# Two convolution layers over 16 images: other gates for the row loads, another place for three row buffers and two inverse transforms

**Profiler page.** How to read it: one execution, slowest core, us unless ns; L and a number is a source line. 1 busy time by engine, 2 the same in 40 slices (tenths; PEclk the granted TensorE clock), 3 DMA queues, 4 the chain that set the end, 5 groups by cost and what they waited for, 6 DMA issues and landing times.

```text
span 3535.5 us, 100423 instructions
## 1 busy us (share of the span) xinstructions
PE 2824.3 (80%) x40520; PEld 1775.0 (50%) x40520; DVE 2897.7 (82%) x5744; ACT 2132.8 (60%) x2593; POOL 1652.0 (47%) x648
## 2 busy tenths in 40 slices
PE   3767767743338999898898999889889989899897
PEld 3766666642213545545454554545455454545545
DVE  7999999945459788988889798887979888888875
ACT  5888888858726555555455555545555554555544
POOL 4777777730044444444444444434444443444533
PEclk9777677775569999999999999999999999999998
DMA  6666666636571728355372826436282644628154
GB/s 197 203 201 203 197 199 200 208 62 129 119 128 29 161 51 186 71 129 119 81 168 44 187 66 134 112 89 151 61 187 52 148 109 92 137 63 192 42 128 97
DMA packets 491724, 453.34 MB, mean 128 GB/s; under 512 B 45141, under 2 KB 488917, under 8 KB 491222
## 3 DMA queue, kind: packets, MB, share of 16 engines
q1 hardware_dynamic: 491222, 446.36, 52.8%
HBM read 294.73 MB, written 142.61 MB: 124 GB/s over the span
## 4 chain that ended last, share of the span: by engine, by line
issue 30%; POOL 23%; PE 8%; DVE 7%; ACT 1%; DMA 1%; SPq 0%; POOLq 0%; ACTq 0%; DVEq 0%
POOL im_win L873 23%; PE ps L1156 5%; DVE im_mid L1000 3%; DVE im_x L985 1%; DVE im_bs L992 1%; PE ps L1137 1%; PE ps L1129 1%; PE ps L1121 1%; DMA im_x<-in_x_dram 1%; PE ps L1172 0%; DVE im_gi L971 0%; ACT im_win L917 0%; DVE im_xe L985 0%; POOLq L872 0%; ACT im_hn L914 0%
## 5 line engine op out<-in xcount | busy, mean ns | idle before, releaser
L873 POOL TENSOR_TENSOR im_win<-im_hn,im_win 128x1024 f16<-128x1024 f32 (+1 forms) x512 | 1101.6, 2154 | 1405.5 <-ACT im_win L917 1396.9
L1156 PE MATMUL ps<-im_mid,im_lw 128*32 128x512 f16 x9792 | 1092.6, 382 | 175.1 <-DVE im_mid L1000 140.3
L1000 DVE COPY im_mid<-im_win 64x2080 f16<-64x2080 f16 (+2 forms) x1152 | 935.9, 822 | 195.9 <-POOL im_win L873 187.8
L1156 PE MATMUL ps<-im_win,im_lw 128*32 128x512 f16 x9216 | 1085.3, 396 | 0.0
L1156 PEld LDWEIGHTS ps<-im_mid,im_lw 128*32 128x32 f16 x9792 | 667.5, 99 | 585.6 <-DVE im_mid L1000 170.4
L258 POOL TENSOR_TENSOR sp_lo<-sp_xt,sp_hi 128x2048 f16<-128x2048 f32 x128 | 522.1, 4079 | 225.6 <-DVE sp_hi L411 187.6
L917 ACT CAST im_win<-im_hn 128x1024 f16<-128x1024 f32 (+1 forms) x512 | 536.9, 1049 | 16.2
L908 ACT ACTIVATE im_hn<-im_x,im_scc 128x1024 f32<-128x1024 f32 x192 | 238.7, 1243 | 500.3 <-PE ps L1137 360.1
L985 DVE SCALAR_TENSOR_TENSOR im_x<-ps,im_q,im_x 128x1024 f32<-128x1024 f32 x384 | 492.7, 1283 | 54.7 <-PE ps L1156 43.5
L1156 PEld LDWEIGHTS ps<-im_win,im_lw 128*32 128x32 f16 x9216 | 467.2, 100 | 3.3
L1137 PE MATMUL ps<-im_win,im_lw 128*64 128x512 f16 x1536 | 436.8, 393 | 9.1 <-DVE im_mid L1000 9.1
(11 more groups left out here) (128 smaller groups left out, 3663.5 us busy)
## 6 DMA issues: line engine op xcount, KB each, us to landing
sp_xt<-in_x_dram SPq DMA_DIRECT2D x128, 1024.0 KB, 5.9
im_x<-in_x_dram SPq DMA_DIRECT2D x384, 256.0 KB, 5.2
out_dram<-im_x SPq DMA_DIRECT2D x384, 256.0 KB, 4.5
im_xe<-in_x_dram SPq DMA_DIRECT2D x128, 256.0 KB, 5.3
out_dram<-im_xe SPq DMA_DIRECT2D x128, 256.0 KB, 3.9
modes<-sp_xi SPq DMA_DIRECT2D x256, 32.0 KB, 4.2
modes_scratch<-mx_g SPq DMA_DIRECT2D x16, 512.0 KB, 8.4
im_gm<-modes_scratch SPq DMA_DIRECT2D x32, 256.0 KB, 6.4
```

The lines of the kernel that those rows point to most:

```text
L873: nc.gpsimd.tensor_tensor(win[a][:, 1, g0:g0 + GC, X0:X0 + W + 1 - a], hn[h][:, :, 0:W + 1 - a], win[a][:, 0, g0:g0 + GC, X0:X0 + W + 1 - ...
L1000: last = nc.vector.tensor_copy(to, of)
L1156: last = nc.tensor.matmul(ps[32 * j:32 * j + 32, bank, W * at:W * (at + count)], lw1[:, wl, j, dx, :], rhs, start=(dx == wl == xl == at == 0),
```

**Timings so far.**

| what | before |
|---|---|
| median of 3 runs | 3538.06 us |
| profiled execution, its own time | 3537.35 us |
| its span | 3535.5 us |
| busy: TensorE, VectorE, ScalarE, GpSimd | 80%, 82%, 60%, 47% of the span |
| same, from 1934 to 2090 us (156 us, one image) | 139.8, 130.0, 85.3, 67.8 us |
| granted TensorE clock in that stretch (1 is full) | 0.96 |
| from one image's statistics to the next one's | 154.4 us (first at 1133.4, 16th at 3448.9) |
| one inverse unit: on TensorE, on VectorE (two pieces) | 1.91 us, 2.46 us |

**Computes.**

```python
# layer 0
x = x + L0(gn(x))     # gn: 16 groups of 2 channels, mean and variance over a group's whole image
# L0(v) = conv1x1(concat(v, dh(v), dw(v))) + bias        dh, dw: differences to the next row, next column
#         + irfft2(32 + 32 rows, 32 columns of modes of rfft2(v), mixed over channels by w1, w2)
# layer 1
x = x + conv3x3(gn(x), weight, padding 1) + bias
```

**Change tried.**

- **Loads.** SyncE loads rows 6 and 7 (of 8 pairs of chunks) of an image at the start of its layer 0, the last when TensorE has finished 6 chunks (`pace`); then the next image's first two pairs when TensorE has finished 8 and 11 chunks; after these comes the load of the modes. The next image's pairs 2 to 5 are loaded right behind the store of the same rows.
- **Row buffers.** Chunks 4 to 6 of the next image are normalised and split after layer 1's chunk 15, where before they stood between its chunks 12 to 15.
- **Inverses.** Two of the four inverse units come before layer 1's first chunk, the others after its chunks 4 and 9 (before: after 2, 5, 8 and 11). Both small matmuls of the statistics stand behind the same piece of layer 0.

```diff
--- before.py
+++ after.py
@@ -65,7 +65,8 @@
 NP = 3
 IP = 4
 EC = 4
-INV = (2, 5, 8, 11)
+INV = (-1, -1, 4, 9)
+INV_HI = (1, 2, 7, 12)
 
 
 
@@ -782,11 +783,9 @@
         def made(a, b, k):
 
             if a == 1:
-                c = 16 + k if is_(b, B - 1) else 20 + k + max(0, k - 12)
-            elif k >= EC + RING - 1 or is_(b, 0):
-                c = k
+                c = 16 + k if is_(b, B - 1) else 20 + k
             else:
-                c = k - 16 if k < EC else 2 * k - 7
+                c = k - 16 if k < EC and not is_(b, 0) else k
             return 32 * b + c, c % 2
 
         def skews(a, k):
@@ -820,9 +819,9 @@
             def load(b, par, m):
 
                 if m < 2:
+
                     wait(sp, xe_in[m], 64 * b)
                     step_over()
-                    wait(sp, o_st[m], 64 * (4 * (b - 2) + 1))
                 else:
                     wait(sp, x_in[m % 2], 64 * (3 * b + (m - 2) // 2))
                     step_over()
@@ -836,9 +835,18 @@
                     sp.dma_start(rows(out, b, m)[r], place(par, 2 * m, 2, slice(32 * r, 32 * r + 32))
                                  ).then_inc(o_st[m % 2], 16)
 
+            def pace(b, k):
+                sp.wait_ge(conv[0], 2 * NC * b + 2 * k)
+                step_over()
+
             def body(b, par, more, inverts):
 
-                load(b, par, NC // 2 - 1)
+                load(b, par, 6)
+                pace(b, 6)
+                load(b, par, 7)
+                for m in range(2 if more else 0):
+                    pace(b, 8 + 3 * m)
+                    load(b + 1, 1 - par, m)
                 if inverts:
                     sp.wait_ge(inv_ps, IP * (b + 2))
                     load_modes(sp, b + 2)
@@ -847,19 +855,15 @@
                 sp.dma_start(mid[0][0:32, :, 0:1, :], win[0][96:128, :, GR - 1:GR, :]).then_inc(below0, 16)
                 for m in range(NC // 2):
                     store(b, par, m)
-                    if inverts and m in (1, 2):
-                        load(b + 2, par, m - 1)
-                    if more and m > 2:
-                        load(b + 1, 1 - par, m - 1)
-
-            load(0, 0, 2)
-            load(0, 0, 3)
+                    if more and 2 <= m < 6:
+                        load(b + 1, 1 - par, m)
+
+            for m in range(2, 4):
+                load(0, 0, m)
             sp.wait_ge(inv_ps, IP)
             load_modes(sp, 1)
-            for m in range(4, 7):
+            for m in range(4, 6):
                 load(0, 0, m)
-            for m in range(2):
-                load(1, 1, m)
             turns(sp, body)
             for i in range(2):
                 sp.wait_ge(o_st[i], 64 * 4 * B)
@@ -882,8 +886,9 @@
                         low(0, b + 1, k)
                 for k in range(NC):
                     low(1, b, k)
-                    if more and 12 <= k < 15:
-                        low(0, b + 1, k - 8)
+                if more:
+                    for k in range(EC, EC + RING - 1):
+                        low(0, b + 1, k)
 
             for k in range(EC + RING - 1):
                 low(0, 0, k)
@@ -943,10 +948,11 @@
                 act.wait_ge(norm_out, b + 1)
                 for k in range(NC):
                     produce(1, b, k, par)
-                    if inverts and k - 3 in INV:
-                        invert(b + 2, INV.index(k - 3), par)
-                    if more and 12 <= k < 15:
-                        produce(0, b + 1, k - 8, 1 - par)
+                    if inverts and k in INV_HI:
+                        invert(b + 2, INV_HI.index(k), par)
+                if more:
+                    for k in range(EC, EC + RING - 1):
+                        produce(0, b + 1, k, 1 - par)
 
             scales(0, 0)
             for i in range(IP):
@@ -1057,6 +1063,8 @@
                     if more and k + 1 < EC - 1:
                         evacuate(0, b + 1, k + 1, 1 - par)
                     skew(1, b, k)
+                    if inverts and k:
+                        invert(b + 2, k - 1, par)
                 for k in range(NC):
                     evacuate(1, b, k, par)
                     if k + RING - 1 == NC - 1:
@@ -1184,11 +1192,15 @@
                     layer0(b, p, par)
                 for p in range(2 * EC - 2 if more else 0):
                     layer0(b + 1, p, 1 - par)
-                    if p in (1, 2):
-                        mean(b, p - 1)
+                    if p == 1:
+                        mean(b, 0)
+                        mean(b, 1)
                 if not more:
                     for i in range(2):
                         mean(b, i)
+                if inverts:
+                    invert(b + 2, 0)
+                    invert(b + 2, 1)
                 for p in range(2 * NC):
                     layer1(b, p)
                     if inverts and p % 2 and p // 2 in INV:
```

**After the run.** The kernel now needs 4.1% more time.

The changed kernel takes 3683.06 us (median of 4 runs, 3678.03 to 3685.89) against 3535.26 us in the runs of the kernel before beside it: a ratio of 1.0414, 95% interval [1.0393, 1.0434]. It is slower by 147.8 us.

The account below looks back on a forecast made before the run. VectorE was taken as busy nearly back to back in both layers, TensorE keeping step. About 5 us lost in each of 14 images, some 70 us, less about 8 us gained in one image, gave 3598 us, between 3535 and 3645.

Parts of the forecast that it names:

- The stall: Layer 0, after chunk 8: VectorE stands 13 to 14 us for the late modes, perhaps 1 us won back.
- VectorE at its wait after 4.5 us: Layer 0: with chunk 8 finished at zero, VectorE comes to its wait for the modes at about 4.5 us.
- TensorE's way to the end of chunk 10 in 8 us: Layer 0: TensorE finishes chunk 10, for which the row load waits, at about 8 us.
- the issue of the row load in 3 us: SyncE's queue in layer 0: the row load ahead of the modes takes about 3 us to issue.
- two transfers of modes with 6.4 us to landing: Layer 0: the two mode transfers take about 1.5 us and land 6.4 us after issue, at about 18 to 19 us.
- The gain: Layer 1 and the gap before it: shorter waits and moved inverse transforms save 7 to 9 us an image.
- VectorE's 7.68 us wait for split rows: Late in layer 1: the 7.68 us go, as the next image's chunks 4 to 6 no longer stand ahead.
- The inverses: Before layer 1: two inverse transforms fill TensorE's gap, layer 1 starts no earlier; about 4 us saved later, some eaten.
- The rows: Late in layer 1: ScalarE's 5.59 us wait for the next image's rows causes VectorE's 7.68 us, which the change removes.
- 13 less 8: Per image that loads modes: 13 us lost less 8 gained, about 5 us lost, in 14 images some 70 us.

**Why the prediction had the right sign and the wrong size.**

The prediction said 3598 us, between 3535 and 3645; the kernel took 3683.06.

**The main cause, shown.** The change put the load of the next modes behind a row load that waits until TensorE has finished 11 chunks of layer 0, while VectorE still waits for these modes after its ninth (chunk 8, counted from 0), in its fixed order. VectorE stood for 11.4 us in each of the 14 images that load modes, and TensorE for about 11 us with it. With that load alone put ahead of the paced row loads the kernel took 3491.19 us instead of 3683.06, 191.9 us less, which is more than the whole loss of 147.8; with that load alone made late in the kernel before, 3634.21 instead of 3537.58.

**The stall: right.** The prediction said 13 to 14 us of standing, about 13 us of loss an image. The trace shows 11.4 us of standing and 1.5 us more in the rest of layer 0, 12.9 together; most of the 1.5 is one group of three copies that took 2.81 us instead of 1.46, beside a GpSimd instruction. Its terms, from the start of chunk 8's evacuation: VectorE at its wait after 4.5 us (4.0 measured), TensorE's way to the end of chunk 10 in 8 us (5.8), the issue of the row load in 3 us (2.1, from its start to the modes' issue), and two transfers of modes with 6.4 us to landing, 7.9 together (7.6). The 6.4 us had been read where the modes also stood behind a load of rows; without one it is 3.8 us. The page "DMA: Bandwidth & Descriptors" of the Trainium skill, section "Queues, rings and completion order", says that each DMA engine takes one queue's descriptors in ring order; the 3.8 and 6.5 us agree with it, though no run here shows the rings. That 13 was forecast and 12.9 lost is partly luck: the standing was set about 2 us too long, and the 1.5 us of slower copies were no term of the forecast.

**The gain: the step that failed.** The prediction credited 7 to 9 us an image, because VectorE's 7.68 us wait for split rows would go and two inverse units would leave layer 1. It counted the whole wait as saved, with the copies' lengths unchanged. The waits did go: over the kernel VectorE's copies waited 36.6 us for GpSimd instead of 187.8. But the copies themselves grew from 935.9 to 1073.5 us, so 137.6 of the 151.2 us came back as longer instructions. Layer 1 fell by 5.6 us an image, 4.9 of it the two inverse units, and the way to it grew by 3.0 us. With the modes' load put early the rest of the change saves 46.4 us, about 3 us an image. Only the last image but one, without inverses, gave what was forecast (8 us): its layer 1 fell by 8.5 us, and its copies did not grow.

**Why the copies grew.** GpSimd's split now runs while VectorE copies, where VectorE earlier stood idle for it: in layer 1, 21.5 us of copies an image lie beside a GpSimd instruction, 9.8 before the change, and the copies are 10.6 us longer. A pair of copies takes 1.39 us with GpSimd idle and about 3.2 us with GpSimd at work throughout (medians over the kernel before: 1.39 and 3.18). With the modes early and half of GpSimd's columns left out, the copies in layer 1 fell from 39.5 to 23.5 us an image, and the kernel from 3491.19 to 3322.62 us. Why the copies of the last image but one still miss GpSimd's work (6.5 us beside it, 7.0 before the change) is not shown; after the change its VectorE has 12.6 us of idle time left in layer 1, and 1.7 in the images with inverses. The page "SBUF — State Buffer" of the Trainium skill, section "Who interferes with whom", says that a copy of VectorE that uses both of its ports and a GpSimd instruction exclude each other, and that whichever issues first holds the shared pair for its whole length. The trace agrees in form: a pair of copies that began 0.60 us after one GpSimd instruction had begun, and met a second one, ended 0.56 us after the second and took 4.55 us. The other way round, a GpSimd instruction that began 0.09 us after a copy took 2.55 us instead of 2.08.

**The inverses.** The prediction let them fill TensorE's gap before layer 1 at no cost to its start, and counted about 4 us saved later. Layer 1's first evacuation came 3.0 us later instead, since VectorE evacuates both units (2.46 us each) ahead of it. With the inverses and the two small matmuls of the statistics put back, and the modes early, the kernel took 3462.78 us, 28.4 us less than with the modes early alone: layer 1 began 3.1 us earlier and took 1.3 us more. VectorE is nearly full there, and moving them cost more than it saved.

**The rows.** Before the change ScalarE stood 5.59 us for the next image's rows. The prediction expected this to end because these rows are now made after layer 1's last chunks. With the old order of making put back, and the modes early, the kernel took 3500.93 us, only 9.7 us more than with the modes early alone, and ScalarE's waits for loaded rows stayed short (12.9 us over the kernel, 138.8 before the change). In the last image but one the earlier loads make 6.9 of layer 1's 8.5 us: the earlier load mattered, the order little.

**The balance.** An image lost 12.9 us in layer 0, 3.0 us before layer 1 and 0.6 us at its end, and won 5.6 us: 10.9 us, in 14 images 153 us. The last image but one, without modes and inverses, won 8.5 us in layer 1 and lost 1.4 us before it. That makes 146 us; measured were 147.8. The prediction's 13 less 8 an image should have been 13 less 2.

**What to carry to other kernels.**

When a load is moved behind a wait in a queue, look at everything behind it in that queue, and at where each of those is waited for by an engine that works in order: here the place of two transfers of 256 KB an image cost 190 us in all. When a wait is to be taken away between two engines that slow each other down, work out what the instructions will cost once they run side by side, before the wait is counted as gain. Idle time on one engine is not free room if the engine that takes up the results is already full.

**What the runs showed of the hardware that was not expected.**

In the kernels with GpSimd's work whole, the sum of VectorE's copies and of their waits for GpSimd moves about half as much as the waits in it (by 79 us, the waits by 155): 1123.7 us before, 1145.0 with the modes late and nothing else changed, 1110.1 after, 1093.5 with early modes, 1097.3 with early modes and the rows made in the old order, 1065.9 with early modes and the inverses put back (each from its group's row: 935.9 + 187.8 and so on). Only GpSimd's shorter instructions brought it far down, to 799.4 us. A duration in the profile thus held waiting that no list of waits shows.

Where two images make one turn of a loop, the step from one image's last evacuation to the next one's first took 3.9 to 4.0 us within a turn, and 9.3 to 10.7 us at its end before the change (five times), 9.4 to 12.2 us after it. TensorE's idle time there is put down to issue; the waits of the kernel before and of the kernel after, from 1400 to 3300 us:

```profile
PE ps L1121 <- issue: 19.4, 5, 4.3
```
```profile
PE ps L1129 <- issue: 26.8, 5, 6.2
```

What makes it was not tried.
